# A column of probabilities and a normalisation's shift, computed by the scalar engine instead of the vector engine

**Profiler page.** How to read it: one execution, slowest core, us unless ns; L and a number is a source line. 1 busy time by engine, 2 the same in 40 slices (tenths; PEclk the granted TensorE clock), 3 DMA queues, 4 the chain that set the end, 5 groups by cost and what they waited for, 6 DMA issues and landing times.

```text
span 288.7 us, 6430 instructions
## 1 busy us (share of the span) xinstructions
PE 225.1 (78%) x1383; PEld 167.3 (58%) x1383; DVE 224.7 (78%) x752; ACT 150.0 (52%) x556; POOL 205.5 (71%) x194
## 2 busy tenths in 40 slices
PE   0499999599897997979966317999999999999000
PEld 0245666256554554645544206999999999998000
DVE  6999889999999999999999967545545665654913
ACT  3243467437476573765616153767676665565000
POOL 3077569809889889889887756777777777777740
PEclk9999999869999999999979555999999999999755
DMA  6960000000100100001011336543334334368655
GB/s 177 314 159 0 1 2 0 2 0 23 37 28 31 37 27 32 32 25 37 31 38 55 103 101 150 151 121 106 100 98 110 90 99 123 81 210 314 179 148 190
DMA packets 31174, 25.71 MB, mean 89 GB/s; under 512 B 4857, under 2 KB 28034, under 8 KB 31139
## 3 DMA queue, kind: packets, MB, share of 16 engines
q1 hardware_dynamic: 22550, 14.75, 18.6%
q0 software_dynamic: 4352, 8.47, 8.8%
q10 hardware_dynamic: 4236, 2.10, 2.6%
HBM read 13.54 MB, written 12.27 MB: 89 GB/s over the span
## 4 chain that ended last, share of the span: by engine, by line
PE 50%; DVE 26%; issue 14%; DMA 3%; POOL 2%; ACT 2%; DVEq 1%; ACTq 1%; POOLq 0%; SPq 0%
PE ps L1011 14%; PE ps L1021 12%; PE ps L928 10%; DVE o_sb L667 6%; PE ps L890 4%; DVE prod L654 4%; PE ps L1002 3%; POOL returned L469 2%; PE ps L1023 2%; DVE top_i L696 2%; DVE rows L709 2%; DVE stats L638 1%; DVE norm L646 1%; DMA back<-returned 1%; DMA bias_bc<-b_o 1%
## 5 line engine op out<-in xcount | busy, mean ns | idle before, releaser
L469 POOL DMA_INDIRECT returned<-y_sb,xt x72 | 71.2, 989 | 22.0 <-issue 17.4
L432 POOL TENSOR_TENSOR outer<-qkv 128x1024 f32<-128x1024 f32 x32 | 62.5, 1954 | 28.4 <-ACT qkv L525 28.0
L460 POOL DMA_INDIRECT dispatched<-rows,slot x64 | 62.5, 976 | 20.1 <-issue 13.9
L928 PE MATMUL ps<-outer,causal 128*128 128x512 f32 x128 | 66.0, 640 | 1.7 <-POOL outer L432 1.7
L864 DVE TENSOR_SCALAR y_sb<-ps,xt 128x128 f32<-128x128 f32 (+1 forms) x80 | 28.0, 350 | 38.5 <-PE ps L1023 36.1
L1011 PE MATMUL ps<-xT,back 128*128 128x128 f32 (+1 forms) x320 | 52.2, 291 | 0.8 <-ACT xT L575 0.3
L1021 PE MATMUL ps<-w_sb,hT 128*128 x320 | 48.4, 277 | 0.0
L583 ACT ACTIVATE hT<-ps,b_col 128x128 f32<-128x128 f32 (+1 forms) x160 | 47.1, 356 | 1.0 <-PE ps L1011 0.7
L1011 PEld LDWEIGHTS ps<-xT,back 128*128 128x128 f32 x320 | 42.5, 196 | 2.9 <-issue 1.1
L1021 PEld LDWEIGHTS ps<-w_sb,hT 128*128 128x128 f32 x320 | 42.1, 192 | 0.4 <-issue 0.2
L654 DVE TENSOR_TENSOR prod<-ps,qkv 128x1024 f32<-128x1024 f32 x32 | 38.9, 1217 | 2.5 <-PE ps L928 2.3
(11 more groups left out here) (153 smaller groups left out, 352.2 us busy)
## 6 DMA issues: line engine op xcount, KB each, us to landing
xt<-dispatched SPq DMA_DIRECT2D x64, 65.0 KB, 2.0
back<-returned SPq DMA_DIRECT2D x8, 512.0 KB, 4.5
x_sb<-x SPq DMA_DIRECT2D x8, 256.0 KB, 4.2
out<-x_sb ACTq DMA_DIRECT2D x8, 256.0 KB, 2.4
dispatched<-padding SPq DMA_DIRECT2D x18, 65.0 KB
returned<-y_sb,xt POOLq DMA_INDIRECT x72, 2.4
w_sb<-w SPq DMA_DIRECT2D x1, 1024.0 KB, 7.0
w_sb<-w SPq DMA_DIRECT2D x2, 512.0 KB, 7.5
```

The lines of the kernel that those rows point to most:

```text
L432: pool.tensor_tensor(outer[:, g % OUTER_RING, :].rearrange("p (h b a) -> p h b a", h=HEADS, b=DH), k, v, ALU.mult).then_inc(outer_done, 1)
L460: pool.indirect_dma_start(out=dispatched[:, :], out_offset=bass.IndirectOffsetOnAxis(ap=slot[:, g * K + k:g * K + k + 1], axis=0), in_=row ...
L469: pool.indirect_dma_start(out=returned[:, :], out_offset=bass.IndirectOffsetOnAxis(ap=xt[:, n % G, D:D + 1].bitcast(I32), axis=0), in_=y_s ...
L928: mm = pe.matmul(ps_run[g % 2][:, u, :], causal[:, :], outer[:, g % OUTER_RING, 512 * u:512 * (u + 1)], start=True, stop=True)
```

**Starting point.**

| | us |
|---|---|
| median of 3 runs | 291.0 (290.65 to 291.62) |
| the profiled execution, its own time | 290.46 |
| its span, first to last instruction | 288.7 |
| PE busy | 225.1 (78%) |
| DVE busy | 224.7 (78%) |
| POOL busy | 205.5 (71%) |
| ACT busy | 150.0 (52%) |
| L709 (probabilities) on DVE, 32 instructions | 19.0, 658 ns each |

**Task.**

```python
# linear attention, 16 heads of 8
scores = jnp.einsum('bhld,bhsd->bhls', Q, K)
causal = jnp.tril(jnp.ones((l, l)))
out = jnp.einsum('bhls,bhsd->bhld', scores * causal, V)      # then wo, bias
# mixture of 8 experts, 2 for each token
probs = jax.nn.softmax(xm @ Wg, axis=-1)
topk_p, topk_i = jax.lax.top_k(probs, 2)
for e in range(E):
    h = jax.nn.relu(xs @ W1[e] + b1[e])
    ye = h @ W2[e] + b2[e]
    y = y + (e_sorted == e)[:, None] * ye
y = y * p_sorted[:, None]                                    # scattered back and added
# whole
x = x + attention(_layernorm(x))
x = x + experts(_layernorm(x))
```

**Change tried.** The product of the two largest exponentials with the reciprocal of their sum (L709, 128x2, four in every batch) goes from VectorE to ScalarE, as an activation whose scale is a column; it runs in the slot after the exponentials. The shift of the second normalisation (L646, minus mean times 1/deviation, 128x1, one in every tile) goes to ScalarE too, in two activations: one negates the mean, the other multiplies by it. VectorE's `max` of the next batch now waits until ScalarE has read the last one.

```diff
--- before.py
+++ after.py
@@ -135,6 +135,7 @@
         log1 = sb("log1", [P, N])
         log2 = sb("log2", [P, N])
         std1 = sb("std1", [P, N])
+        negmean = sb("negmean", [P, N])
         gx = sb("gx", [P, N, E])
         stats = sb("stats", [P, N, 6])
         mv = sb("mv", [P, N, 2])
@@ -234,7 +235,7 @@
         att_mm, x2_done = sem("att_mm"), sem("x2_done")
         stats2_raw, stats2_done, log2_done, rstd2_done, norm2_done = (
             sem("stats2_raw"), sem("stats2_done"), sem("log2_done"), sem("rstd2_done"), sem("norm2_done"))
-        rows_done, gx_done, std1_done = sem("rows_done"), sem("gx_done"), sem("std1_done")
+        rows_done, gx_done, std1_done, negmean_done = sem("rows_done"), sem("gx_done"), sem("std1_done"), sem("negmean_done")
         center_done, gate_mm, gate_done, gate_o_mm, gate_o_done, gate_b_step, gate_b_done = (
             sem("center_done"), sem("gate_mm"), sem("gate_done"), sem("gate_o_mm"), sem("gate_o_done"), sem("gate_b_step"), sem("gate_b_done"))
         logits_done = sem("logits_done")
@@ -505,6 +506,25 @@
                 wait(act, log2_done, g + 1)
                 act.activation(norm2[:, g, 0:1], log2[:, g:g + 1], ACT.Exp, scale=-0.5).then_inc(rstd2_done, 1)
 
+            def negative_mean2(g):
+                wait(act, stats2_done, g + 1)
+                act.activation(negmean[:, g:g + 1], mv2[:, g, 0:1], ACT.Identity, scale=-1.0).then_inc(negmean_done, 1)
+
+            def shift2_out(g):
+                wait(act, rstd2_done, g + 1)
+                wait(act, negmean_done, g + 1)
+                act.activation(norm2[:, g, 1:2], norm2[:, g, 0:1], ACT.Identity, scale=negmean[:, g:g + 1]).then_inc(norm2_done, 1)
+
+            def probabilities(g):
+                if g % T < T - 1:
+                    return
+                wait(act, top_done, g + 1)
+                wait(act, grec_done, batches(g))
+                wait(act, ids_done, 1)
+                for u in range(T):
+                    act.activation(rows[:, g + 1 - T + u, :, D + 1], top[:, u, 0:K], ACT.Identity,
+                                   scale=grec[:, u:u + 1]).then_inc(chosen_done, 1)
+
             def normalize(g):
                 wait(act, norm_done, 1 + (g >= AHEAD[1].start) + (g >= AHEAD[2].start))
                 wait(act, T1_done, g + 1 - RING)
@@ -557,8 +577,8 @@
             deviation1(0)
             act.wait_ge(gate_mm, 1)
             act.activation(wqkv_sb[:, 3 * D:PROJ], ps_gate, ACT.Identity).then_inc(gate_done, 1)
-            tile_slots([(10, variance_log2), (10, scale2_out), (10, exponentials), (2, qkv_out), (1, xnT_out), (6, qT_out), (10, rows_out),
-                        (0, normalize), (7, oT_out), (0, deviations_ahead)], N)
+            tile_slots([(10, variance_log2), (10, scale2_out), (10, negative_mean2), (10, exponentials), (2, qkv_out), (11, probabilities),
+                        (1, xnT_out), (6, qT_out), (10, shift2_out), (10, rows_out), (0, normalize), (7, oT_out), (0, deviations_ahead)], N)
 
             act.wait_ge(w_ffn, (2 + HC) * 16)
             bias_at = {}
@@ -641,10 +661,6 @@
                 wait(dve, stats2_raw, g + 1)
                 dve.bn_aggr(mv2[:, g, :], stats2[:, g, :]).then_inc(stats2_done, 1)
 
-            def shift2_out(g):
-                wait(dve, rstd2_done, g + 1)
-                dve.tensor_scalar(norm2[:, g, 1:2], mv2[:, g, 0:1], -1.0, norm2[:, g, 0:1], ALU.mult, ALU.mult).then_inc(norm2_done, 1)
-
             def attend(g):
                 wait(dve, run_done, g + 1)
                 wait(dve, qkv_done, g + 1)
@@ -687,6 +703,7 @@
                     return
                 b = g // T
                 wait(dve, exp_done, T * (b + 1))
+                wait(dve, chosen_done, T * b)
                 for u in range(T):
                     dve.max(top[:, u, :], expd[:, u, :]).then_inc(top_done, 1)
                 dve.tensor_reduce(gsum[:, :], expd[:, :, :], AX_X, ALU.add).then_inc(gsum_done, 1)
@@ -703,11 +720,6 @@
                                   ALU.is_equal).then_inc(pick_done, 1)
                 wait(dve, gsum_done, b + 1)
                 dve.reciprocal(grec[:, :], gsum[:, :]).then_inc(grec_done, 1)
-                wait(dve, grec_done, b + 1)
-                wait(dve, ids_done, 1)
-                for u in range(T):
-                    dve.tensor_scalar(rows[:, g + 1 - T + u, :, D + 1], top[:, u, 0:K], grec[:, u:u + 1], None,
-                                      ALU.mult).then_inc(chosen_done, 1)
                 wait(dve, pick_done, b + 1)
                 with nc.allow_low_precision("zero or one is exact in bfloat16"):
                     dve.tensor_reduce(picked[:, b, 0:T, :], pick[:, :, :, :].rearrange("p t k e -> p t e k"),
@@ -837,7 +849,7 @@
             dve.wait_ge(consts, 2)
             dve.tensor_copy(ps_expert, expert_no[:, :]).then_inc(expert_done, 1)
             tile_slots([(0, gate_bias), (6, stats2_out), (6, mean2_out), (5, add_residual), (5, softmax_start), (7, softmax_end), (1, attend_sum),
-                        (0, attend), (0, scales_ahead), (7, places), (6, shift2_out),
+                        (0, attend), (0, scales_ahead), (7, places),
                         (2, state_out), (FIRST_TABLE_AFTER, first_table)], N)
 
             dve.wait_ge(w_ffn, (2 + HC) * 16)
```

**Outcome.** New time over old: 0.971, so faster.

The changed kernel takes 282.3 us (median of 10 runs, 281.07 to 282.94), the kernel before, beside it, 290.6 us (288.91 to 291.62): a ratio of 0.971, with a 95% interval of 0.969 to 0.973. The span of the profiled execution went from 288.7 to 279.8 us, 8.9 us less.

The account below looks back on a forecast made before the run. GpSimd was taken to bind from about 66 to 146 us, TensorE's 90 us of experts to follow unchanged. Gains of 6.4 us at the first end and 3.6 at the other sum to 10.0: 281.0 us, range 277.5 to 286.0.

Parts of the forecast that it names:

- the saturated stretch: About 66 to 146 us: GpSimd binds at 4.41 us a slot; taking L709 off VectorE gives nothing there.
- The first end: First group of probabilities: ending TensorE's wait and slow matmuls saves 3.56, 1.83 and about 1.0 us, together 6.4 us.
- The clock: TensorE behind its idle time: lower clock costs 1.83 us on four matmuls, about 1.0 on the slot's rest.
- The other end: Last groups of probabilities: 2.4 us, 0.6 and about the same, shifts about 0.3, ScalarE costing about 0.3; 3.6 us.
- The 0.3 us counted for the shifts: Last tiles: taking the second normalisation's shifts off VectorE gives about 0.3 us of the 3.6 us.
- The step that failed: Experts' stage: VectorE's end starts the experts, whose 90 us on TensorE follow unchanged, so the sum is 10.0 us.
- The strongest way to a slower time: ScalarE's added activations delay copies TensorE awaits, 0.2 us in each of some 30 slots: about 296 us; slower 0.05.
- the 0.3 us that the forecast had counted: Last tiles: ScalarE's additional small activations ahead of the last exponentials cost about 0.3 us.

**Why the prediction was right.**

The forecast was 281.0 us, with a range of 277.5 to 286.0; measured were 282.3 us against 290.6 (ratio 0.971, 0.969 to 0.973). The main cause is that the two-column products of the probabilities no longer wait on VectorE for GpSimd. With the probabilities alone moved to ScalarE the kernel took 280.9 us, with the shift alone moved 289.6, a ratio of 0.998 that holds no difference. Left on VectorE, but cut into single columns that do not wait, they gave 283.0 us.

- **Where the saturated stretch lies.** The forecast said that from about 66 to 146 us GpSimd binds, at 4.41 us for a slot, and that the products of the probabilities on VectorE only wait out GpSimd's work there. Right: a slot takes 4.42 us after the change too, while VectorE's busy time over the run fell by 21.6 us.
- **The first end.** It said that the first group of four products (4.78 us, against 0.61 for the last) makes TensorE idle 3.56 us and pushes its clock down, and that 6.4 us of this reach GpSimd. The first dispatch came 6.25 us earlier (66.64 to 60.39 us). GpSimd's part in it was shown by moving one GpSimd operation of 2.12 us by one slot: the unchanged group then took 1.06 us, the first dispatch came at 60.40 us, and the kernel took 285.7 us.
- **The clock.** About 2.8 of those 6.4 us were counted for the lower clock. From TensorE's ranking of the tokens to the first dispatch it took 9.03 us before and 6.45 us after, so the size, 2.6 us, was right; that all of it is the clock was not. Two kernels that keep both computations on VectorE, one with single-column products and one with the GpSimd operation moved, show the granted clock at its upper level, 2.4 GHz (1.00 from 57 to 61 us), where before it was at the lower one, 1.2 GHz (0.50), and this way took 7.15 us in both. By this comparison the clock is worth 1.9 us. The other 0.7 us are a wait that the forecast did not name: VectorE makes the shift late, ScalarE waits 2.35 us for it and TensorE 0.52 us behind that. The clock's part is also not there in every execution: with only the shift moved, TensorE idled the same 3.56 us and the clock stayed up. How often it falls is not known, since one execution of each kernel was traced.
- **The other end.** It counted 3.6 us in the last tiles. TensorE's first matmul with an expert's weights came 9.88 us earlier (176.17 to 166.29 us), 3.63 us beyond the 6.25, so the size was right. Its terms were too: from the reciprocal to its next step VectorE took 2.65, 0.74 and 0.73 us in the last three groups before (starts 143.95, 158.89 and 172.18 us) and 0.12, 0.11 and 0.12 us after, 3.8 us less together, where 2.4, 0.6 and 0.6 were counted. The 0.3 us counted for the shifts show nowhere: with the shift left on VectorE the kernel took 280.9 us.
- **The step that failed.** It said that the experts, whose 90 us on TensorE follow, carry the whole sum to the end. GpSimd's returns set that end. Between its first dispatch and its first return GpSimd had one wait, 3.4 us for the last slots; with that gone it is saturated, so 3.04 of the 3.6 us arrive, and 0.44 us are given back in the returns (91.87 to 92.31 us). That wait was all that this end could give. With the bias matmuls of the second layer left out, VectorE scaled TensorE's last output 5.0 us earlier and the kernel took 281.6 us, against 281.3 with them. The sum along GpSimd, 6.25 + 3.04 - 0.44 = 8.85 us, is the difference of the spans, 8.9 us; that of the medians is 8.35 us.
- **The strongest way to a slower time** was more work on ScalarE ahead of the copies that TensorE waits for. ScalarE's busy time rose by 17.5 us, but TensorE was busy throughout the 14 us from 53 to 67 us. One place shows the load: in the last tiles ScalarE starts the last exponentials 3.68 us after it takes up the last normalisations (156.96 to 160.64 us), against 3.34 us before (166.69 to 170.03), about the 0.3 us that the forecast had counted, and VectorE waits 2.06 us for them instead of 0.74. GpSimd did not wait for it, so it did not reach the time.

The Trainium skill's page SBUF — State Buffer, "Who interferes with whom", says that VectorE in a two-port mode and GpSimd block each other for whole instructions, and the Trainium skill's page Vector Engine (DVE) Microarchitecture Reference, section 5.1, that an instruction with a single source of two elements in SBUF, written to SBUF, runs in such a mode. The runs here agree: the 128x2 form took up to 2162 ns beside GpSimd's tensor operations, the 128x1 form 202 to 215 ns in all 64 instances. Which mode an instruction ran in, no trace shows.

**What to carry to other kernels.**

The small VectorE instruction whose least and greatest duration differed tenfold here (214 and 2162 ns) was waiting and not working, though the profile counts it as busy. Where a profile shows such a spread, look at what GpSimd does in those very microseconds, and try another form of the instruction (here one column instead of two) or another slot for the GpSimd operation before the work is moved to another engine. When the gain of one stage is summed, follow the engine that has no waits at all to the end of the kernel: a gain at a stage's start counts only as far as that engine had idle time or starts earlier itself.

**What the runs showed that was not expected.**

- One blocked instruction per GpSimd operation: in the first group the four products did not wait once for the run of three GpSimd operations, but each time one got through as an operation ended (53.27 against 53.25 us) and the next product waited for the next operation, 2.16 and 1.99 us. In the second group the first product alone took 2.14 us from 73.37 us. It waited out an outer product that GpSimd started only at 73.52 us; the other three together took about 0.4 us. Beside GpSimd's dispatches alone a group took 0.86 us (at 159.10 us), with GpSimd idle 0.61.
- The same 3.56 us of idle time on TensorE was followed by the lower clock in one execution (0.50 from 57 to 61 us) and by the full clock in another (1.00). The first was the kernel before, the second the one with only the shift moved; the clock's part of the difference on GpSimd's path is 1.9 us.
- A kernel's own executions show the same kind of spread. Of 13 executions of the kernel before, in one series, three have a mean granted clock of 0.922 to 0.923 and took 288.4 to 289.3 us; the other ten have 0.915 to 0.917 and took 288.7 to 292.1 us. In which part of the span their clocks differ is not on record.
- Moving the products off VectorE was not the only way to win the 0.7 us behind the first ranking: either computation on ScalarE was enough (6.45 us with only the products moved, with only the shift moved and with both; 7.15 us with neither).
